# Dividing the attention probabilities ahead of their transposes, and values stored straight into their blocks

## The diff under test

Row sums are taken on VectorE from the exponentials, and GpSimd multiplies the exponentials by the reciprocals before TensorE transposes them. The value product takes the values as stationary operand and puts out the transposed result (head dimension on the partitions), so the result's own transposes are gone. The V product's result is written directly into the two zero-padded blocks by one instruction for each image, in place of 8 DMAs a turn. The rows of the output weights are put in the new order of heads on the host, and the order of the work on all engines is changed.

```diff
             def turn(t, more, more_ln):
...
                 sp.dma_start(h_res.rearrange("p (a l) -> p a l", a=L1), h0_rows[t]).then_inc(S["res_loaded"], 16)
-                if more:
-                    stack_values(t + 1)
-                else:
+                if not more:
                     prefetch_c()
...
                 def prob_transposes(c):
-                    pe.wait_ge(S["s_exp"], 4 * t + c + 1)
+                    pe.wait_ge(S["s_normed"], 4 * t + c + 1)
...
                 def values_chunk(c):
                     pe.wait_ge(S["pt_lo"], 4 * t + c + 1)
                     if c == 0:
-                        pe.wait_ge(S["v_stacked"], 16 * 8 * (t + 1))
-                    if c >= 1:
-                        pe.wait_ge(S["o_ready"], 4 * t + c)
+                        pe.wait_ge(S["dqt_lo"], t)
+                        pe.wait_ge(S["v_lo_ready"], 2 * t + 2)
+                    if c == 2 and qkv:
+                        pe.wait_ge(S["qt_lo"], 2 * u + 1)
                     for j in range(CH // 2):
                         pair = c * CH // 2 + j
-                        for n, (pp, vp) in enumerate(((0, 0), (0, 1), (1, 0))):
-                            for i in range(IMGS):
-                                r = slice(i * T, i * T + T)
-                                last = nc.tensor.matmul(out_bank[r, 2 * j * VW:(2 * j + 2) * VW], p_t[:, c % 2, pp, j, r],
-                                                        v_bd[:, vp, i, :, pair], start=(n == 0), stop=(n == 2))
+                        rows, at = slice(pair % 2 * T, pair % 2 * T + T), pair // 2 % 4 * P
+                        for i in range(IMGS):
+                            o = O_BANKS[c // 2][rows, at + i * T:at + i * T + T]
+                            for n, (pp, vp) in enumerate(((0, 0), (0, 1), (1, 0))):
+                                last = nc.tensor.matmul(o, v_bd[:, vp, i, pair], p_t[:, c % 2, pp, j, i * T:i * T + T],
+                                                        start=(n == 0), stop=(n == 2))
...
-                    product(G[1], x_t, Q, 1, S["q_pe"], FRONT)
+                    product(G[1], x_t, Q, 1, S["q_pe"])
...
                 elif att:
                     prob_transposes(0)
                     score_chunk(2)
                 if qkv:
-                    product(G[1], x_t, Q, 1, S["q_pe"], BACK)
                     product(G[2], x_t, K, 0, S["k_pe"], FRONT)
-                if att:
-                    pe.wait_ge(S["dqt_lo"], t)
-                    values_chunk(0)
+                if att and qkv:
                     prob_transposes(1)
-                    if qkv:
-                        score_chunk(3)
+                    score_chunk(3)
                 if qkv:
                     product(G[2], x_t, K, 0, S["k_pe"], BACK)
+                    if att:
+                        values_chunk(0)
...
-                if att:
-                    values_chunk(1)
-                    prob_transposes(2)
-                if qkv:
+                    if att:
+                        prob_transposes(2)
+                        values_chunk(1)
                     product(G[0], x_t, K, 1, S["k_pe"], BACK)
...
-                if att:
-                    pe.wait_ge(S["o_ready"], 4 * t + 4)
-                    if qkv:
-                        pe.wait_ge(S["qt_lo"], 2 * u + 2)
-                    transpose8(o_n, M[0], M[1], S["ot_pe"])
...
             def values_half(u, half, bank):
                 dve.wait_ge(S["v_hi_ready"], 2 * u + half + 1)
-                hs = slice(16 * half, 16 * half + 16)
-                V.scalar_tensor_tensor(v_lo[:, hs, 0:HD], bank[:, :].rearrange("p (h d) -> p h d", d=HD), XS / (XS * WS),
-                                       v_hi[:, hs, 0:HD], ALU.mult, ALU.subtract).then_inc(S["v_lo_ready"], 1)
+                for i in range(IMGS):
+                    last = V.scalar_tensor_tensor(v_block(1, i, half), v_image(bank, i), XS / (XS * WS), v_block(0, i, half),
+                                                  ALU.mult, ALU.subtract)
+                last.then_inc(S["v_lo_ready"], 1)
...
-                def normalise(c):
-                    dve.wait_ge(S["av_pe"], 4 * t + c + 1)
...
+                def summed(c):
+                    dve.wait_ge(S["s_exp"], 4 * t + c + 1)
+                    V.reduce_sum(sums[:, c % 2], scores[:, c % 2], AX.X).then_inc(S["s_summed"], 1)
+                    dve.wait_ge(S["s_summed"], 4 * t + c + 1)
+                    V.reciprocal(inv[:, c % 2], sums[:, c % 2]).then_inc(S["inv_ready"], 1)
...
                     rotate_half(u, 0, G[0], S["q_scaled"], S["q_rotated"])
                 if att:
                     dq_nibbles()
+                    summed(0)
                     dq_masks(0, 4)
+                    summed(1)
+                if qkv:
+                    rotate_half(u, 1, G[1], S["q_scaled"], S["q_rotated"])
+                if att:
+                    masked(2)
                     p_lo(0)
-                    masked(2)
-                if qkv:
-                    rotate_half(u, 1, G[1], S["q_scaled"], S["q_rotated"])
-                if att:
-                    normalise(0)
+                    summed(2)
                     masked(3)
                     p_lo(1)
...
                 if att:
+                    p_lo(2)
+                    o_lo(0)
                     dq_masks(8, 12)
                 if qkv:
                     rotate_half(u, 1, G[0], S["k_scaled"], S["k_rotated"])
                 if att:
-                    normalise(2)
                     p_lo(3)
-                    normalise(3)
                     dq_masks(12, 16)
+                    o_lo(1)
                 if qkv:
                     lo8(k_t, M[2], M[3], S["kt_hi"], S["kt_lo"], 2 * u, 1.0)
...
+                def normed(c):
+                    pool.wait_ge(S["inv_ready"], 4 * t + c + 1)
+                    Gp.tensor_tensor(scores[:, c % 2], scores[:, c % 2], inv[:, c % 2].unsqueeze(2).broadcast_to([P, CH, T]),
+                                     ALU.mult).then_inc(S["s_normed"], 1)
...
                     less_max(0)
                     less_max(1)
-                    dq_adds(1, 2)
+                    normed(0)
+                    normed(1)
```

More of the change, by code:

```diff
@@ L216, in wait_ahead, with v_block, v_image @@
             nc.vector.tensor_copy(carrier[0:1, 1:2], carrier[0:1, 0:1])
+        def v_block(part, i, r):
+            return v_bd[r * T:r * T + T, part, i, :, r * HD:r * HD + HD]
+        def v_image(bank, i):
+            return bank[i * T:i * T + T, :].rearrange("p (h d) -> p h d", d=HD)
         def col(name):
@@ L535, in body @@
                     transpose8(rot, M[2], M[3], S["kt_pe"])
-                    product(G[2], x_t, V, 1, S["v_pe"], FRONT)
+                    product(G[2], x_t, V, 1, S["v_pe"])
                 if att and not qkv:
@@ L689, in values_half @@
                 act.wait_ge(S["v_pe"], 2 * u + half + 1)
-                act.wait_ge(S["v_stacked"], 16 * 8 * u)
-                nc.scalar.activation(v_hi[:, 16 * half:16 * half + 16, 0:HD], bank[:, :].rearrange("p (h d) -> p h d", d=HD),
-                                     ACT.Copy, scale=XS / (XS * WS)).then_inc(S["v_hi_ready"], 1)
+                act.wait_ge(S["av_pe"], NCH * u)
+                if isinstance(u, int) and u == 0:
+                    act.wait_ge(S["zeros_ready"], 1)
+                for i in range(IMGS):
+                    last = nc.scalar.activation(v_block(0, i, half), v_image(bank, i), ACT.Copy, scale=XS / (XS * WS))
+                last.then_inc(S["v_hi_ready"], 1)
             def body(t, att, qkv, ln):
@@ L707, in p_hi, with o_hi @@
                                          ACT.Copy, scale=PS).then_inc(S["pt_hi"], 1)
+                def o_hi(half):
+                    if half == 0:
+                        act.wait_ge(S["wo_pe"], 2 * t)
+                    act.wait_ge(S["av_pe"], 4 * t + 2 * half + 2)
+                    nc.scalar.activation(o_t[:, 0, 4 * half:4 * half + 4].rearrange("p k t -> p (k t)"), O_BANKS[half][:, :], ACT.Copy,
+                                         scale=1.0 / PS).then_inc(S["ot_hi"], 1)
                 def dq_terms(v0, v1):
@@ L759, in body @@
                 if att:
+                    p_hi(0)
+                    dq_terms(2, 3)
+                    exps(2)
                     p_hi(1)
-                    dq_terms(2, 4)
-                    exps(2)
+                    dq_terms(3, 4)
                     exps(3)
@@ L773, in body @@
                     p_hi(2)
+                    o_hi(0)
                 if qkv:
@@ L776, in body @@
                 if att:
+                    dq_terms(8, 10)
                     p_hi(3)
-                    dq_terms(8, 12)
+                    dq_terms(10, 12)
+                    o_hi(1)
                 if qkv:
@@ L995, in p_lo, with o_lo @@
                                            ALU.subtract).then_inc(S["pt_lo"], 1)
-                def normalise(c):
```

(33 more changed lines are left out.)

80 lines of the change are left out of this document (33 added, 47 removed).

## The computation

```python
h = _L0_tok_ref(L0_tok_A_abslog, L0_tok_A_phase, x, 1024)      # (32 images, 64 tokens, 1024)
h = h + _L0_attn_ref(_layernorm(h, axis=-1), wq, wk, wv, wo)
h = h + _L0_ffn_ref(_layernorm(h, axis=-1), qweight, lut4, lut8, bias)

def attention_fwd(x, wq, wk, wv, wo, n_heads=32):
    xq, xk, xv = ((x @ w.T).reshape(B, T, n_heads, hd) for w in (wq, wk, wv))
    xq, xk = rotary_pos_emb(xq), rotary_pos_emb(xk)
    scores = jnp.einsum('bqhd,bkhd->bhqk', xq, xk) * hd ** (-0.5)
    scores = jnp.where(causal[None, None], scores, NEG_INF)
    probs = jax.nn.softmax(scores, axis=-1)
    out = jnp.einsum('bhqk,bkhd->bqhd', probs, xv).reshape(B, T, C)
    return out @ wo.T
```

## Where the time went without the edit

| | |
|---|---|
| median of three runs | 1215.8 us (1214.75 to 1215.98) |
| profiled execution, its time / its span | 1214.23 us / 1212.5 us |
| granted TensorE clock over the span | 0.968 |
| TensorE busy | 1094.0 us, 90% |
| VectorE / ScalarE / GpSimd busy | 778.2 / 445.5 / 467.6 us |
| one loop turn, from values chunk 0 to the next turn's | 371.15 to 423.35 us: 52.20 us |
| busy in 415 to 467 us: TensorE / VectorE / ScalarE / GpSimd | 51.51 / 32.85 / 22.81 / 24.19 us |
| last turn, 980 to 1032 us: TensorE busy, granted clock | 31.82 us, 0.70 |

### Profiler output for the unedited kernel

One profiled execution on the slowest core, in us unless ns is written; L12 is line 12 of the kernel. 1 busy time (PEld: TensorE's weight loads), 2 busy tenths in 40 slices (PEclk: granted clock), 3 DMA queues, 4 the chain that ended last, 5 costly groups with the idle time before them and its releaser, 6 DMA issues.

```text
span 1212.5 us, 21773 instructions
## 1 busy us (share of the span) xinstructions
PE 1094.0 (90%) x7616; PEld 590.0 (49%) x7616; DVE 778.2 (64%) x1451; ACT 445.5 (37%) x729; POOL 467.6 (39%) x401
## 2 busy tenths in 40 slices
PE   0577397999999999999999999999999967999998
PEld 0465344545555455555545455454545534544554
DVE  8999576655748566574855657585574757655553
ACT  5233154525435253443625435362543522101100
POOL 2767201625436263453626435272543533000000
PEclk9988789999999999999999999999999977999999
DMA  2355365234251423424143252423424173221221
GB/s 93 123 185 191 124 179 137 41 93 84 61 120 26 106 48 84 94 60 109 31 101 61 74 112 42 106 36 96 78 62 106 27 201 122 79 103 71 104 104 52
DMA packets 171229, 112.95 MB, mean 93 GB/s; under 512 B 131008, under 2 KB 157760, under 8 KB 171200
## 3 DMA queue, kind: packets, MB, share of 16 engines
q1 hardware_dynamic: 171200, 112.58, 35.7%
HBM read 49.36 MB, written 29.10 MB: 65 GB/s over the span
## 4 chain that ended last, share of the span: by engine, by line
PE 46%; DVE 16%; SPq 12%; DMA 10%; issue 7%; POOL 3%; ACT 2%; DVEq 0%; ACTq 0%; POOLq 0%
PE bank L407 34%; SPq L280 10%; DMA s_work<-h_scratch 6%; DMA s_work<-in_qwords 4%; DVE s_work L1045 3%; PE bank L398 3%; POOL s_work L1253 3%; PE bank L461 2%; PE bank L476 2%; PE bank L385 2%; ACT s_work L717 2%; PE bank L386 2%; DVE s_work L926 2%; DVE s_weights L894 1%; DVE s_work L910 1%
## 5 line engine op out<-in xcount | busy, mean ns | idle before, releaser
L407 PE MATMUL bank<-s_weights,s_work 128*128 128x512 f16 x3840 | 867.2, 381 | 8.7 <-DVE s_work L926 5.3
L407 PEld LDWEIGHTS bank<-s_weights,s_work 128*128 128x128 f16 x3840 | 370.9, 98 | 430.2 <-DVE s_work L1065 8.7
L1253 POOL TENSOR_TENSOR s_work<-s_work 128x512 f32<-128x512 f32 x232 | 297.7, 1283 | 162.5 <-ACT s_work L717 146.5
L717 ACT ACTIVATE s_work<-s_work 128x512 f32<-128x512 uint16 x248 | 171.6, 717 | 69.1 <-DVE s_work L1045 37.2
L1257 POOL TENSOR_TENSOR s_work<-s_work 128x512 f32<-128x512 f32 x64 | 66.8, 1044 | 308.9 <-DVE s_work L989 308.9
L680 ACT ACTIVATE s_work<-bank 128x512 f16<-128x512 f32 x160 | 85.8, 586 | 175.0 <-PE bank L398 175.0
L926 DVE SCALAR_TENSOR_TENSOR s_work<-bank,s_work 128x512 f16<-128x512 f32 x160 | 102.7, 681 | 40.0 <-ACT s_work L680 39.8
L699 ACT ACTIVATE s_work<-s_work 128x512 f32<-128x512 f32 x64 | 40.1, 627 | 225.3 <-POOL s_work L1257 225.3
L1065 DVE SCALAR_TENSOR_TENSOR s_work<-bank,s_work 128x512 f32<-128x512 f32 x32 | 22.0, 686 | 129.3 <-DMA s_work<-h_scratch 127.5
L385 PE MATMUL bank<-s_work 128*128 128x256 f32 x128 | 47.8, 461 | 63.1 <-DVE s_work L917 61.7
L398 PE MATMUL bank<-s_ident,s_work 128*128 128x128 f32 x640 | 86.3, 280 | 14.1 <-DVE s_work L944 14.1
(11 more groups left out here) (90 smaller groups left out, 910.1 us busy)
## 6 DMA issues: line engine op xcount, KB each, us to landing
s_work<-h_scratch SPq DMA_DIRECT2D x48, 512.0 KB, 4.4
s_work<-s_work SPq DMA_DIRECT2D x384, 64.0 KB, 2.1
s_work<-in_w_t SPq DMA_DIRECT2D x32, 512.0 KB, 4.1
h_scratch<-s_work SPq DMA_DIRECT2D x32, 512.0 KB, 3.4
s_work<-s_work SPq DMA_DIRECT2D x128, 66.0 KB
out_h<-s_work SPq DMA_DIRECT2D x16, 512.0 KB, 2.9
wf_scratch<-s_work SPq DMA_DIRECT2D x15, 256.0 KB, 3.0
s_weights<-wf_scratch SPq DMA_DIRECT2D x4, 960.0 KB, 12.9
```

Of the source, the lines that this page charges most:

```text
L407: last = nc.tensor.matmul(bank[:, :], x[:, xp, k], w(k, wp, half), start=(k == 0 and n == 0), stop=(k == KT - 1 and n == 2))
L717: nc.scalar.activation(dq_term[:, v % 2] if v else dq_w, dq_mask[:, v % 4], ACT.Copy, scale=dq_lut[:, v:v + 1]).then_inc(S["dq_termed"], 1)
L1253: Gp.tensor_tensor(dq_w, dq_w, dq_term[:, v % 2], ALU.add).then_inc(S["dq_sum"], 1)
```

## Forecast, written ahead of the run

TensorE sets the pace, but its wait for the first normalised probabilities, in a chain through the code words, stretches the turn from 52.2 to 56.1 us: +59 over 15 turns, about 2 back in the last; 1271 us, range 1238 to 1300.

## Timing with the edit

The edit cost 5.7% of the run time.

| | before | after |
|---|---|---|
| median | 1215.3 us | 1284.5 us (1282.2 to 1285.3) |
| ratio, 95% interval | | 1.057 (1.0549 to 1.0591) |
| span of the profiled execution | 1212.5 us | 1280.3 us |
| one loop turn, first scores to first scores | 52.2 us (410.56 to 462.75) | 57.0 us (425.28 to 596.18, three turns) |

The account below looks back on a forecast made before the run.

Parts of the forecast that it names:

- The saving: Loop on TensorE: eight result transposes (0.9 us a turn) and a 0.49 us wait go, 15 x 1.4 us, some 20 us.
- The wait ahead of the first probability transposes: TensorE, there at 419.3, waits over 4 us until 423.7 for row sum, reciprocal and GpSimd product behind the lookup's nibbles.
- The period: Loop turn: 34.5 us from K transposes to first probability transposes plus 21.6 to the next K transposes, 56.1 us, +3.9.
- the result's low part: In the loop, placed ahead of K's low part, it was to cost 0.7 us.
- the step that takes this wait for the loss: Loop: the wait of over 4 us lengthens the turn by 3.9 us, +59 over 15 turns; without it, 1196 us.
- other side: Strongest opposing case: without value stacks the code words land over 4 us early, the wait vanishes, 1196 us; faster 0.12.
- The clock: TensorE's clock, slower after the waits, could add more time; no size given.
- The last turn: The turn that ends the kernel was to give back about 2 us.

## Looking back

### Why the prediction was right on the time, and what its reason missed

The main cause of the 69 us: four row sums on VectorE and four products on GpSimd a turn went into fixed lists that TensorE's loop hangs on in more than one place. Without them, and with everything else of the change, the kernel takes 1185.8 us, 27 us less than before. With them executed, but with no transpose waiting for them, it takes 1278.5 us. So of the 98.8 us that they cost, 92.8 come from their load in the two lists, waits between the lists included, and 6 us on top, not much more than the noise, from the transposes having to wait for normalised values. VectorE's sums alone cost 52 us, GpSimd's products alone 60 us. A part of the latter is VectorE's: with the products alone it is busy for 837.2 us in place of 771.3, with the same instructions, and the lookup's masks take 126.9 us of it in place of 85.0.

- **The saving** (0.9 us of transposes and a 0.49 us wait, some 20 us in all) was sized about right, partly by luck. Without sums and products the 15 turns take 763.1 us against 788.0 before, and the 13 in the middle 51.1 against 52.5 us, the 1.4 us of the sum. But two terms that it left out cancel there: each chunk of value products takes 0.58 us in place of 0.50 by the starts of the groups, 0.3 us a turn, and the kernel before also waited 0.19 to 0.46 us near the end of six of these 13 turns, which goes too. In the changed kernel the saving is covered by waits.
- **The wait ahead of the first probability transposes** (over 4 us) is there: 3.4 to 4.5 us in the 13 middle turns of the loop, 4.21 in the one measured in detail, with VectorE's sum behind the lookup's unpacking of its codes, as foretold.
- **The period** (56.1 us from the chain between K transposes, stacking, residual, code words and sum) came out at 57.0 us, and 15 turns at 66 us in place of 59. The errors of its two parts partly cancel. From the K transposes to the first probability transposes it is 33.8 us in one turn (518.39 to 552.14) in place of 34.5, and from there to the next K transposes 23.6 us (to 575.72) in place of 21.6, 57.3 us in all in this turn; of the 2.0 us more in the second part, 1.3 are the slower clock behind the wait and 0.3 the value products, both named by the prediction but not in its sum. No wait came ahead of the K transposes from the result's low part, for which the prediction had set 0.7 us. The code words are on that chain: loading them a turn early gave 22.6 us.
- **What failed is the step that takes this wait for the loss**, from which it follows that the time comes back once the sum is ahead of the lookup. The prediction's own other side (1196 us once the wait vanishes) rests on it. With the sum and product of chunk 0 at the front the wait vanished and the kernel took 1281.0 us; with chunk 1's sum ahead of the lookup's unpacking too, 1297.9 us. Behind the first wait stood a second limit almost as late. The lookup's adds on GpSimd start 27.15 us into the turn in place of 20.4, since the mask of chunk 3, its subtraction, exponential, sum and product all come first. Where the third value product had to wait in a kernel with both sums and products, it started 5.03 or 5.04 us after them. That would be at 32.2 us, where TensorE arrives at 32.7. With the adds where they are, removing the first wait could give 0.5 us a turn and no more; 3.5 us in all were measured.
- **Why the adds are late.** In the kernel where no transpose waits for the sums, the mask of chunk 3 starts 18.8 us into the turn (556.94 less 538.12), in the one without sums and products at 15.25: three sums of 0.9 us, 1.35 us for which the third waits for its exponential, and masks of the lookup that run longer beside GpSimd's product, less idle time that VectorE had. From there to the adds it takes 8.1 us in place of 5.2, with chunk 3's sum and product in between. This splitting is read from two traces; no run takes each piece away by itself.
- **The clock** was left out of the sum as something that "could add more". It fell behind the wait (granted 0.67 from 552.14 to 557.31) and 12 matmuls took 1.3 us longer. It fell as well in the kernel where no transpose waits for the sums, behind a wait of 2.21 us for the mask of chunk 3 (0.67, 1.6 us longer), so the 92.8 us hold a part of this kind. Keeping it up with extra matmuls gave 6.8 us in all, since the second limit took the rest.
- **The last turn** was to give back 2 us. From its first scores to the end of the kernel it is 230.5 us after and 228.6 before: 1.9 us lost. Without sums and products it is 224.4, so the rest of the change gives back 4.2 us there and they take 6.1.
- **The other side** (words over 4 us early once the value stacks are gone, 1196 us) did not come. VectorE takes up the words 4.54 us after the first scores in place of 4.81.

What stays open: which order of the sums and products would bring the kernel under 1215 us, if any does. Of the two other orders tried with the full computation one gained 3.5 us on the change, hardly clear of the noise, and one lost 13. Loading the code words a turn early helped most (1262.0 us), but was not tried together with another order. Whether the lookup's terms ahead of the high part on ScalarE could be moved was not tried.

### What to carry to other kernels

When engines run fixed lists that feed each other, a wait on the busiest engine is only the last of several limits. Before moving an instruction to remove it, note the start of two or three later milestones relative to the turn's begin, and take from each how early it could have been: the gain of a repair is the distance to the next limit (here 0.5 us of 4.2), not the wait. To tell dependency from load, run the kernel with the added work kept and its result written aside; here 93 of 99 us were still there, so they were load. And look for work that was not touched and yet takes longer: here VectorE's, beside GpSimd's products. Engines that are busy a third to two thirds of the time can still have no room in the stretch that counts.

### What the runs showed of the hardware

Some operations of VectorE got longer while a GpSimd pass ran. Beside GpSimd's products (2.41 us for two), two tensor-tensor operations with both inputs in SBUF went from 0.29 and 0.23 us to 1.02 and 1.08. One of the lookup's masks, 0.28 us in the middle, reached 1.36 us, the same in the kernel before beside the adds. Row reductions (0.69) and operations that read PSUM (0.47 and 0.68) kept their time. The Trainium skill, "SBUF — State Buffer", section "SBUF: two separate sides", says that GpSimd and VectorE's operations in a two-port mode or with two SBUF inputs take one pair of ports by an exclusive lock for a whole instruction. The two lengthened tensor-tensor operations have two SBUF inputs. They ended at 535.49 and 536.60, and GpSimd's pair of products had its middle at 535.3 and its end at 536.52, so this trace agrees. The masks have one SBUF input, and whether they run in a two-port mode the trace doesn't show.

TensorE's clock was granted at 1.00 through the 4.21 us of idle time and at 0.67 in the 5.2 us of work behind it, then at 1.00 again, that is at the lower of its two levels (1.2 GHz) for part of that work. After a wait of 2.42 us with chunk 0's sum at the front, the next 12 matmuls of 512 columns spanned 2.76 us, as at full clock. With the work kept and no transpose waiting for it, TensorE waited 0.91 and 2.21 us with 0.65 us of work between; the clock was 1.00 through the second wait and 0.67 in the 5.2 us behind it.
